# Graph network on one core: the first convolution's shift, table load and edge bound prepared in the counting stage, and its first bias in a buffer of its own

**Trace summary.** The page is one execution under the profiler, slowest core; times in us unless marked ns, Lnnn a source line. Parts: engine busy times, 40 slices in busy tenths (PEclk is TensorE's granted clock), DMA queues, the critical chain, the costliest instruction groups (busy, mean ns, idle before and its releaser), DMA issues. The chain is left out here.

```text
span 1857.5 us, 21919 instructions
## 1 busy us (share of the span) xinstructions
PE 1683.4 (91%) x8782; PEld 1173.0 (63%) x8782; DVE 870.3 (47%) x1951; ACT 508.1 (27%) x878; POOL 323.2 (17%) x251
## 2 busy tenths in 40 slices
PE   5999997799999999998898789859999999998897
PEld 4766675644646546787765677548776465545784
DVE  6765568443456356643453345375641112376501
ACT  0220124441434323213362336232121111221320
POOL 0000000602304102322240224221200000222120
PEclk9999999899999998998999899959999989989899
DMA  4577675633003003403000200001203010202200
GB/s 146 215 272 275 263 272 203 183 149 119 23 1 115 0 1 92 141 1 108 1 1 1 91 1 2 0 23 52 91 17 125 0 58 0 86 0 97 81 11 28
DMA packets 44095, 155.34 MB, mean 84 GB/s; under 512 B 5826, under 2 KB 9210, under 8 KB 38636
## 3 DMA queue, kind: packets, MB, share of 16 engines
q1 hardware_dynamic: 42546, 152.35, 23.3%
q10 hardware_dynamic: 1448, 1.59, 0.2%
HBM read 141.86 MB, written 12.07 MB: 83 GB/s over the span
## 5 line engine op out<-in xcount | busy, mean ns | idle before, releaser
L437 PE MATMUL PS<-hot_src,hot_dst 125*125 125x447 bf16 (+4 forms) x1600 | 225.5, 301 | 19.0 <-DVE hot_src L268 19.0
L437 PEld LDWEIGHTS PS<-hot_src,hot_dst 125*125 125x125 bf16 x1600 | 185.4, 138 | 73.6 <-issue 20.6
L63 PE MATMUL PS<-part_w_high,part_x_high 128*128 128x512 f32 (+1 forms) x392 | 149.2, 381 | 4.3 <-DVE all_X L1368 2.3
L63 PE MATMUL PS<-part_w_low,part_x_high 128*128 128x512 f32 (+1 forms) x392 | 147.5, 376 | 0.0
L63 PE MATMUL PS<-part_w_high,part_x_low 128*128 128x512 f32 (+1 forms) x392 | 146.8, 374 | 0.0
L1449 POOL TENSOR_TENSOR part_w_low<-all_W,part_w_high 128x2048 fp32r<-128x2048 f32 x19 | 90.0, 4739 | 297.6 <-ACT part_w_high L1444 297.6
L63 PE MATMUL PS<-all_W,part_h_columns 128*125 128x512 f32 x240 | 108.2, 607 | 6.8 <-POOL part_h_columns L967 6.8
L848 POOL TENSOR_SCALAR part_hidden_columns<-all_XN 125x512 f32<-125x512 f32 x13 | 25.2, 1965 | 470.5 <-POOLq L2915 321.5
L63 PE MATMUL PS<-all_W,part_hidden_columns 128*125 128x512 f32 x240 | 105.0, 592 | 0.0
L266 DVE TENSOR_SCALAR hot_dst<-iota,ids 125x625 bf16<-125x625 f16 x160 | 61.0, 381 | 69.3 <-PE PS L437 69.2
L63 PEld LDWEIGHTS PS<-part_w_high,part_x_high 128*128 128x128 f32 x392 | 75.0, 191 | 19.3 <-issue 3.2
(11 more groups left out here) (408 smaller groups left out, 3098.7 us busy)
## 6 DMA issues: line engine op xcount, KB each, us to landing
all_W<-in_basis SPq DMA_DIRECT2D x32, 2048.0 KB, 8.2
all_W<-in_L_gnn_mw SPq DMA_DIRECT2D x6, 2048.0 KB, 12.1
all_W<-in_L_ffn_W_exp SPq DMA_DIRECT2D x8, 1024.0 KB, 5.6
all_W<-in_L_ffn_experts SPq DMA_DIRECT2D x8, 1024.0 KB, 5.7
all_W<-in_lora_fc SPq DMA_DIRECT2D x8, 1024.0 KB, 9.7
mixed_dram<-all_W SPq DMA_DIRECT2D x2, 2048.0 KB, 15.8
all_W<-mixed_dram SPq DMA_DIRECT2D x2, 2048.0 KB, 8.9
late<-in_L_gnn_cw SPq DMA_DIRECT2D x3, 1024.0 KB, 5.2
```

Of the source, the lines that this page charges most:

```text
L63: last = pe.matmul(out, lhsT, rhs, start=(n == 0), stop=(n == len(pairs) - 1))
L437: return pe.matmul(PS[0:P, bank, at:at + end - first], hot_dst[:, slot, m * P:(m + 1) * P], hot_src[:, slot, first:end], start=(c == first ...
```

**Starting point.**

| | us |
|---|---|
| median of 3 runs | 1855.73 (1853.88 to 1856.9) |
| profiled execution, its own time | 1859.47 |
| its span | 1857.5 |
| TensorE busy (matmuls) | 1683.4 (91%) |
| VectorE / ScalarE / GpSimd busy | 870.3 / 508.1 / 323.2 |
| TensorE busy in 318 to 332, granted clock 0.52 | 2.60 of 14 |
| TensorE busy in 360 to 380, granted clock 0.83 | 16.08 of 20 |
| its first 32 "up" matmuls, from 363.92 | 16.92 |
| its next 16, from 381.54 | 7.03 |
| TensorE busy in 380 to 400, granted clock 1.00 | 19.89 of 20 |

**Computes.**

```python
def _genconv(x, src, dst, t, w1, b1, lg, lb, w2, b2):
    m = relu(x[src]) + EPS
    z = m * t
    zmax = segment_max(z, dst)
    e = exp(z - zmax[dst])
    denom = segment_sum(e, dst)
    alpha = e / (denom[dst] + 1e-16)
    agg = segment_sum(alpha * m, dst)
    h = agg + x
    h = relu(_ln(h @ w1 + b1, lg, lb))
    return h @ w2 + b2

x1 = _genconv(x, src, dst, *p['c0'])
x2 = x1 + relu(_ln(_genconv(x1, src, dst, *p['c1']), lng_1, lnb_1))
x3 = x2 + relu(_ln(_genconv(x2, src, dst, *p['c2']), lng_2, lnb_2))
return concatenate([x1, x2, x3], axis=1) @ cw + cb
```

**Modification.** The shift of the first convolution is computed in the counting stage: VectorE's steps stand behind its chunks 56, 77 and 80, TensorE's behind its chunks 66 and 69, in the bank of the mixes, and the 13th mix waits for the shift. At chunk 77 and at chunk 69 of VectorE's loop its round work stands behind the new lines (round 1 is added at chunk 77). ScalarE loads the table of exp and ln in the counting stage too. The flag for too many edges is no longer made from the largest count of each row, with five reductions, but from sums that ScalarE's copies of the turned counts accumulate and one reduction over the rest. The first bias has a buffer of its own, loaded as the convolution begins. GpSimd's ten subtractions that make the first relation's counts move behind its aggregation work, and with them the stores of the relation counts and the loads that wait for them. ScalarE copies one tile of edges ahead of the exponentials instead of three.

```diff
     CASTS_AFTER = 5
+
+
+    SHIFT_HALF = 12
+    SHIFT_AT = (56, 77, 80)
+    SHIFT_TURN, SHIFT_SPREAD = 66, 69
+    shift = Shift(b, lambda name, n: (S["first_" + name], n), 0, COUNT_BANKS, 256)
...
                     row_extremes(dve, b, S, m)
+                if c == SHIFT_AT[0]:
+                    dve.wait_ge(S["temperatures_in"], 16)
+                    dve.wait_ge(S["x_extremes"], 2 * TILES)
+                    shift.tile_extremes(dve)
+                if c == SHIFT_AT[1]:
+                    shift.all_extremes(dve)
+                if c == SHIFT_AT[2]:
+                    shift.shift(dve)
...
                 act.wait_ge(S["turned"], d + 1)
                 act.activation(CT[:, 0:4, d * P:(d + 1) * P], PS[0:P, d, 0:4 * P].rearrange("p (s n) -> p s n", s=4),
-                               ACT.Copy).then_inc(S["ct_out"], 1)
+                               ACT.Copy, accum_out=b.edge_sums[:, d:d + 1]).then_inc(S["ct_out"], 1)
...
                 tile_root(act, b, S, "pre", m)
+            act.preload_act_table_set("natural_log_exp_and_others")
             steps = 0
...
                 elif half == 0:
                     pe.wait_ge(S["mixed_out"], h // 2)
                     pe.wait_ge(S["pre_columns"], TILES)
+                    if h == SHIFT_HALF:
+                        pe.wait_ge(S["first_shift"], 2)
...
                 while halves_done < len(MIX_AFTER) and MIX_AFTER[halves_done] == c:
                     mix(halves_done)
                     halves_done += 1
+                if c == SHIFT_TURN:
+                    pe.wait_ge(S["mixed_out"], SHIFT_HALF // 2)
+                    shift.turn(pe)
+                if c == SHIFT_SPREAD:
+                    pe.wait_ge(S["padding"], 1)
+                    shift.spread(pe)
...
-    rows = [(f"L0_gnn_mb1_{layer}", 0), (f"L0_gnn_mb2_{layer}", D2)]
+    rows = [(f"L0_gnn_mb1_{layer}", 0)] if layer else []
+    rows += [(f"L0_gnn_mb2_{layer}", D2)]
...
+class Shift:
...
+    def tile_extremes(self, dve):
+        b, ext = self.b, self.b.ext
+        at = self.at
+        dve.tensor_reduce(ext[0:P, 0:1], b.extremes[:, :, 0], AX.X, ALU.max).then_inc(at("ext", 0)[0], 1)
+        dve.tensor_reduce(ext[0:P, 1:2], b.extremes[:, :, 1], AX.X, ALU.min).then_inc(at("ext", 0)[0], 1)
+        dve.wait_ge(*at("ext", 2))
+        dve.tensor_scalar(ext[0:P, 0:2], ext[0:P, 0:2], 0.0, 1e-7, ALU.max, ALU.add).then_inc(at("ext", 0)[0], 1)
+        dve.wait_ge(*at("ext", 3))
+        dve.tensor_scalar(ext[0:P, 2:4], ext[0:P, 0:2], self.temperature, None, ALU.mult).then_inc(at("ext", 0)[0], 1)
+        dve.wait_ge(*at("ext", 4))
+
+        dve.tensor_tensor(ext[0:P, 4:5], ext[0:P, 2:3], ext[0:P, 3:4], ALU.max).then_inc(at("ext_tile", 0)[0], 1)
+        dve.scalar_tensor_tensor(ext[0:P, 5:6], ext[0:P, 2:3], -1.0, ext[0:P, 3:4], ALU.mult, ALU.subtract
+                                 ).then_inc(at("ext_tile", 0)[0], 1)
+        dve.wait_ge(*at("ext_tile", 2))
+
+        dve.tensor_tensor(ext[0:P, 5:6], ext[0:P, 5:6], ext[0:P, 4:5], ALU.add).then_inc(at("ext_tile", 0)[0], 1)
+
+    def turn(self, pe):
+        b = self.b
+        pe.wait_ge(*self.at("ext_tile", 3))
+        pe.transpose(b.psum[0:2, self.bank, 0:P], b.ext[0:P, 4:6], b.ident[0:P, 0:P]).then_inc(self.at("ext_turned", 0)[0], 1)
+
+    def all_extremes(self, dve):
+        b, at = self.b, self.at
+        dve.wait_ge(*at("ext_turned", 1))
+        dve.tensor_reduce(b.ext[0:2, 6:7], b.psum[0:2, self.bank, 0:P], AX.X, ALU.max).then_inc(at("ext_all", 0)[0], 1)
+        dve.wait_ge(*at("ext_all", 1))
+        dve.tensor_scalar(b.corner[:, :], b.ident[0:2, 0:2], b.ext[0:2, 6:7], None, ALU.mult).then_inc(at("ext_all", 0)[0], 1)
+
+    def spread(self, pe):
+        b = self.b
+        pe.wait_ge(*self.at("ext_all", 2))
+        pe.matmul(b.psum[:, self.bank, self.spread_at:self.spread_at + 2], b.ones[0:2, :], b.corner[:, :], start=True, stop=True
+                  ).then_inc(self.at("ext_everywhere", 0)[0], 1)
+
+    def shift(self, dve):
+        b, at = self.b, self.at
+        dve.wait_ge(*at("ext_everywhere", 1))
+        place = b.psum[:, self.bank, self.spread_at:self.spread_at + 2]
+        dve.tensor_scalar(b.ext[:, 7:8], place[:, 0:1], -1.0, None, ALU.mult).then_inc(at("shift", 0)[0], 1)
+        dve.tensor_scalar(b.ext[:, 4:5], place[:, 1:2], -WIDE_RANGE, None, ALU.add).then_inc(at("shift", 0)[0], 1)
...
-    EDGES_AHEAD = 3
+    EDGES_AHEAD = 1
...
-            self.b1, self.b2 = V[0:P, 0:D2], V[0:P, D2:D2 + D]
+            self.b1, self.b2 = V[0:P, 0:D2] if layer else first_bias[0:P, :], V[0:P, D2:D2 + D]
...
     def most_rows_vector(dve):
-        for m in range(TILES):
-            dve.tensor_reduce(most[:, m:m + 1], b.late[0:P, m * PADDED:(m + 1) * PADDED], AX.X, ALU.max).then_inc(A["most"], 1)
-        dve.wait_ge(A["most"], TILES)
+
+        dve.tensor_reduce(b.edge_sums[:, 6:7], b.late[0:P, 0:TILES * PADDED].rearrange("p (s n) -> p s n", s=TILES)
+                          [:, 0:4, 4 * P:5 * P], AX.XY, ALU.max).then_inc(A["most"], 1)
+        dve.wait_ge(A["most"], 1)
         for n in range(2):
-            dve.tensor_reduce(most[:, TILES + n:TILES + n + 1], most[:, 0:TILES], AX.X, ALU.max).then_inc(A["most"], 1)
+            dve.tensor_reduce(most[:, n:n + 1], b.edge_sums[:, :], AX.X, ALU.max).then_inc(A["most"], 1)
 
     def most_edges_vector(dve):
         dve.wait_ge(A["most_turned"], 1)
-        dve.wait_ge(*layers[0].at("ext_all", 2))
         dve.tensor_reduce(ext[0:2, 6:7], PS[0:2, 7, EDGES_AT:EDGES_AT + P], AX.X, ALU.max).then_inc(A["most_all"], 1)
         dve.wait_ge(A["most_all"], 1)
         dve.tensor_scalar(corner[:, :], b.ident[0:2, 0:2], ext[0:2, 6:7], None, ALU.mult).then_inc(A["most_all"], 1)
...
                     sp.wait_ge(*L.before.at("x_rows", TILES))
                 else:
+                    sp.dma_start(first_bias[:, :], t["L0_gnn_mb1_0"].partition_broadcast(128)).then_inc(S["first_bias_in"], 16)
                     for rows in ROW_PARTS:
                         sp.dma_start(b.edges_dram[rows, :], b.late[rows, 0:TILES * PADDED]).then_inc(S["edges_stored"], 16)
                     sp.dma_start(b.counts_dram[:, :], b.total.rearrange("p m n -> p (m n)")).then_inc(b.total_stored, 16)
-                    sp.wait_ge(S["first_counts"], len(PIECES))
-                    for n, c in enumerate((b.first_counts, b.second_counts)):
-                        for rows in ROW_PARTS:
-                            sp.dma_start(b.relations_dram[n, rows], c[rows]).then_inc(b.relations_stored, 16)
-                    sp.wait_ge(b.relations_stored, 64)
-
-                    load_conv_rows(sp, b, t, L.slot, S["rows_in"], L.layer)
                     sp.wait_ge(b.total_stored, 16)
-                    sp.wait_ge(b.mixed_stored, 16)
-                L.load_next(sp)
+                if L.before:
+                    L.load_next(sp)
                 own_max_sync(sp, L)
                 sp.wait_ge(*L.at("own_done", 1))
                 if L.before:
...
                     sp.wait_ge(S["edges_stored"], 32)
                 sp.dma_start(cw, t["L0_gnn_cw"][L.layer * D:(L.layer + 1) * D, :].rearrange(
                     "(k p) n -> p k n", p=128)).then_inc(A["cw_in"], 16)
+                if not L.before:
+                    sp.wait_ge(S["first_counts"], len(PIECES))
+                    for n, c in enumerate((b.first_counts, b.second_counts)):
+                        for rows in ROW_PARTS:
+                            sp.dma_start(b.relations_dram[n, rows], c[rows]).then_inc(b.relations_stored, 16)
+                    sp.wait_ge(b.relations_stored, 64)
+
+                    load_conv_rows(sp, b, t, L.slot, S["rows_in"], L.layer)
+                    sp.wait_ge(b.mixed_stored, 16)
+                    L.load_next(sp)
...
-                if L.layer == 0:
-                    for m, first, end, k, at in PIECES:
-                        pool.tensor_tensor(b.first_counts[:, k, at:at + end - first], b.total[:, m, first:end],
-                                           b.second_counts[:, k, at:at + end - first], ALU.subtract
-                                           ).then_inc(L.S["first_counts"], 1)
...
+                if L.layer == 0:
+                    for m, first, end, k, at in PIECES:
+                        pool.tensor_tensor(b.first_counts[:, k, at:at + end - first], b.total[:, m, first:end],
+                                           b.second_counts[:, k, at:at + end - first], ALU.subtract
+                                           ).then_inc(L.S["first_counts"], 1)
...
             for m in range(DVE_MESSAGES):
                 message(dve, layers[0], m).then_inc(layers[0].S["own_message"], 1)
-            tile_extremes_vector(dve, layers[0])
-            all_extremes_vector(dve, layers[0])
-            shift_vector(dve, layers[0])
-            most_rows_vector(dve)
             for L in layers:
                 S, layer = L.S, L.layer
```

(66 more changed lines are left out.)

**After the run.** About level: a run takes 0.35% less time than it did.

The changed kernel takes 1848.49 us (median of 8 runs, 1846.75 to 1851.34), the kernel before, beside it, 1856.32 us (1853.12 to 1857.62). The ratio is 0.9965, with a 95% interval of 0.9954 to 0.9977: 6.5 us faster, between 4.3 and 8.5 us. (The two medians differ by 7.8 us.) The profiled execution took 1848.89 us, its span is 1847.0 us.

A forecast was written before the change was run, and what follows sets the result against it. It took TensorE to bound the counting stage, and a serial start, then GpSimd, to hold TensorE up at the first convolution. Gain 12.7 less loss 8.2 gave 4.5 us faster, 1851.2 us, range 1846.5 to 1856.

The forecast's parts named there:

- The bias in its own buffer: First convolution: the first bias, loaded into a separate buffer, lands long before it is used; no size given.
- The projection's start: First convolution: TensorE's own sums release the first projection near 354 us instead of 363.92, 9.9 us earlier, without idle time.
- The clock's share: First convolution: the first projection's 32 matmuls take 14.1 instead of 16.92 us at full clock, another 2.8 us gained.
- The earlier start of the terms: Start of the first convolution: work moved out lets GpSimd's first low part end near 329.9 instead of 333.1, gaining 3.2 us.
- The bound that was named: Start of the first convolution: GpSimd's own messages, ending at 328.58 us, limit how early its first low part ends.
- The whole term: First convolution: total gain of 12.7 us, from 9.9 us earlier projection and 2.8 us shorter matmuls.
- The new stall: Counting stage: VectorE waits for turned extremes before adding a round, so the mix needing the shift starts late; loss 8.2 us.
- Its price by the clock: Counting stage: idle time lowers TensorE's clock, slowing 16 mix and 50 chunk matmuls by 2.6 us in all.
- Nothing later takes it back: After the counting stage: nothing absorbs the 8.2 us loss, since TensorE releases each round and the tail.
- The rows that come late: First convolution: rows other than the first bias move late, with some 6 us to spare.
- The way to a slower kernel that was named: Late subtractions and stores hold back the second bias, VectorE's rows come some 6 us late: about 1857.5 us; slower had chance 0.07.

**Why the prediction was right, with the stall read from the wrong rows.**

It forecast 1851.2 us, 4.5 us faster, as 12.7 us won in the first convolution less 8.2 us lost in the counting stage. Measured were 1848.49 us and 6.5 us (4.3 to 8.5). Both large terms and their signs held. The changed kernel was run a second time with its own trace (1849.13 us); both traces are given below.

**Main cause: the order of work on GpSimd, together with the first bias in a buffer of its own.** Before, GpSimd did ten subtractions (8.02 us) that only a later block needs ahead of its aggregation work, and TensorE's first projection waited 5.83 us for that work and then ran 32 matmuls in 16.92 us. With the subtractions behind the aggregation, the stores and loads that depend on them later and the first bias in its own buffer, and nothing else changed, the kernel took 1843.07 against 1854.56 us, ratio 0.9948 (0.9931 to 0.9965): 9.6 us. Its trace has 9.0 us of that between the convolution's start and TensorE's first turn of hidden rows, right behind those 32 matmuls (49.1 against 58.1 us). GpSimd worked in the order of its program: before, the aggregation began at 351.8 us, when the last subtraction ended, though VectorE's first result for it was there near 345.6 us. By the Trainium skill, "Perfetto Trace Analysis", section "Tensor Engine Instruction (MATMUL, LD_WEIGHTS)", ScalarE, VectorE and GpSimd take their instructions strictly first in, first out; the trace agrees.

**The bias in its own buffer: a part of that cause, named without its price.** The prediction said only that the bias lands long before it is used. In the kernel before, the first bias came with rows that were loaded behind the stores of the relation counts, and these waited for the subtractions: VectorE waited 14.12 us for them, until 374.12 us, and the hidden rows were ready 0.34 us before TensorE turned them. An earlier projection alone would therefore have run into this wait. With the shift moved and this load left as it was, TensorE did wait for the hidden rows, 1.08 us. How the 9.6 us divide between the order and the buffer was not measured.

**The projection's start: forecast 9.9 us earlier, seen 9.5 and 8.6 us.** The two terms that it names, 5.83 us of waiting and 3.2 us of earlier start, make 9.0 us; the other 0.9 us of the 12.7 rest on no row. From the convolution's start to the first projection it was 41.4 us before, 31.8 and 32.8 us in the two traces of the change. The clock's share was forecast as 2.8 us and was 3.0 (16.92 against 13.97 us).

**The earlier start of the terms: forecast 3.2 us, seen 2.5 to 5.1 us.** With the shift ready at the start, and the table load, the edge bound and two edge copies out of the way (the runs do not part these), TensorE's sums began 2.7 us behind the convolution's start instead of 6.2. The stretch from the start to the turn of the hidden rows fell from 58.1 to 53.3 us where GpSimd's order was left alone, and from 49.1 to 45.6 and 44.0 us where it was changed too (46.6 in the second trace of the change). The spread goes with the clock, which this term left out: TensorE's granted clock was at 0.94 and 0.95 in the stretch from 6 to 8 us behind the start where 44.0 and 53.3 us were seen, and still at 0.50 there in the two traces of the change. The bound that was named, GpSimd's own messages ahead of its first low part, was there: by the trace they ended at 331.74 us and the low parts followed at once. The whole term, forecast as 12.7 us, was 12.5 us (58.1 to 45.6) in one trace of the change and 11.5 us in the other.

**The new stall: the mechanism was right, its place was not.** The prediction said that VectorE would wait for the turned extremes with a round's add still ahead of it, and that the 13th mix would then wait for the shift. So it was: TensorE waited 4.31 us on VectorE's shift. But the rows it was sized on, at 189 to 207 us, belong to the chunks 96 to 100 (the mix at 205.07 us is the 20th half, not the 13th). In the kernel before the chunks 66 to 70 run at 137 to 144 us, and the 13th half at 144.00 us. The two rounds are alike but for a DMA wait, so the size came out near, which is luck in part: 8.2 us forecast, 7.1 us between the same two mixes in the trace (24.52 against 17.43 us), 7.5 us in the second one (24.91). The wait was forecast 0.5 us too long (4.8 us). Its price by the clock was forecast as 2.6 us and was 2.2 us in one trace (the mix took 1.72 us more and the five chunks behind it 0.45 us more) and 2.6 us in the other (1.72 and 0.85 us). With the steps ten chunks later there was no such wait and the kernel took 1840.01 us, 7.6 us less than the change by the ratios.

**Nothing later takes it back: right.** It could have been that the later wait for a basis DMA shrinks by what the stall costs; in the first trace of the change it was 2.10 instead of 4.23 us. But kernels without the stall waited 2.5 to 4.2 us there and kernels with it 2.1 to 3.9 us, three traces each, so one trace against one shows only the spread between executions. And the kernel that avoids the stall got back 7.6 us, about as much as the stall costs where it stands.

**The rows that come late: right.** The second bias and the last bias were issued at 382.3 and 382.7 us and landed some 5 to 7 us later; VectorE first needs them at 398.57 us. The way to a slower kernel that was named did not come near: the spare time was about 10 us, 6 forecast. The first 296 us behind the first turn of hidden rows agree within 0.1 us in all six traces, so the later loads held nothing up there.

So moving the shift as it was done cost 7.1 to 7.5 us and brought, with the other work taken out of the start, 2.5 to 5.1 us. Without the part on GpSimd and the bias it made the kernel 3.5 us slower (1858.29 us, ratio 1.0019, 1.0007 to 1.0031). The change is faster because of what was done on GpSimd and with the first bias, and is faster still with the shift's steps ten chunks later.

What stays open: the sum by the trace is -12.5 + 7.1 = -5.4 us (-11.5 + 7.5 = -4.0 in the second), the measured ratio says -6.5 (-8.5 to -4.3). The 1 to 2 us between are inside the interval; from the first turn of hidden rows to the end the traces differ by up to 4.3 us (1473.1 to 1477.4), all but 0.1 us of it more than 296 us behind that turn, far from anything that the change edits. What makes the clock rise 6 us behind the convolution's start in one execution and 10 to 14 us behind it in another, with the same work, is open. That the bias needs a buffer of its own was not tried: in the trace of the change the loads that it would share are issued at 382.3 us, while the first projection of the first tile is done near 364.6 us.

**What to carry to other kernels.**

Before work is moved off a serial start, look at what stands on the in-order engines behind it: here eight microseconds of work for a later block, put ahead of the chain that releases TensorE, cost more than the serial start itself. Follow what waits for such work too: here the load of the first bias did, and it was the next chain in line. A round trip between two engines that is hidden under other work (reduce, turn, reduce, spread, scale) is cheap only where neither engine has something long between its steps; here VectorE's two adds of 3.75 us stood between the third step and the last and the trip cost 7.1 to 7.5 us, and ten chunks further on the same round trip cost 0.5 us, about what its two operations on TensorE take. When a stage repeats, count the rounds on the timeline before sizing anything on its rows: whoever takes a later round reads its DMA waits into the sum.

**What the runs showed of the hardware.**

The price of a wait on TensorE depended on its length, and not smoothly. Behind waits of 2.10 and 2.48 us the 16 mix matmuls took 1.92 us, as at the granted clock of 1.00; behind 3.15 us 2.30, behind 3.66 us 2.72, behind 3.85 us 2.77, and behind 4.23, 4.30 and 4.31 us 3.64 us. The 50 chunk matmuls that followed took 6.93 us behind the two shortest and 7.37 to 8.18 us behind the others. In all that is nothing behind the two shortest, 1.6 us behind 3.15 to 3.85 us and 2.2 to 2.6 us behind 4.23 us and more. Length alone does not decide it: behind 2.57 or 2.58 us without work late in the stage, the 16 matmuls took 1.92 us in five traces and 3.00 us in one, where the granted clock was 0.50 from 302 to 305 us.

```profile
197.86 1.92 PE L449 MATMUL PS<-all_W,mixer 120*32 120x512 f32 x16 [2.10 <-DMA all_W<-in_basis]
```

ScalarE's copies that also sum (`accum_out`) each bring an instruction of their own that reads the accumulator, 0.19 to 0.23 us:

```profile
319.68 0.57 ACT L379 ACTIVATE late<-PS 125x500 f32<-125x500 f32 x1
320.15 0.19 ACT L379 ACTIVATION_READ_ACCUMULATOR late<-PS 125x1 f32 x1
```

By the trace it cost nothing here: VectorE's last copy of the stage ended later, at 324.61 us, and ScalarE's last read at 322.86 us.

A GpSimd operation with two inputs of 125x512 took 1.28 us, VectorE's with the same shape 0.68 us. By the Trainium skill, "GPSIMD Engine Reference", section "4.1 Engine selection", elementwise work with two inputs is about twice as slow on GpSimd; the trace agrees, with 1.9 times.
